# A second layer norm computed after the dispatch instead of before it, in a graph network with a mixture of experts

**Profile.** How to read it: one execution, slowest core, us unless ns; L and a number is a source line. 1 busy time by engine, 2 the same in 40 slices (tenths; PEclk the granted TensorE clock), 3 DMA queues, 4 the chain that set the end, 5 groups by cost and what they waited for, 6 DMA issues and landing times.

```text
span 547.9 us, 8416 instructions
## 1 busy us (share of the span) xinstructions
PE 488.1 (89%) x3123; PEld 411.9 (75%) x3123; DVE 400.3 (73%) x688; ACT 303.5 (55%) x588; POOL 220.4 (40%) x164
## 2 busy tenths in 40 slices
PE   2898988999999999999899706999999999999982
PEld 2666766888888888888687504889898989989772
DVE  6698689999888888862588631618786777878884
ACT  3566674454554455453477701938567595856610
POOL 4888118584444444334037750000414052140634
PEclk9999889999999999999899857999999999999977
DMA  8600029600000000000447866622447183553200
GB/s 220 143 2 1 0 87 317 203 1 1 0 1 1 1 0 2 1 0 1 174 121 167 202 147 203 148 78 77 119 138 204 51 262 75 179 154 115 77 18 15
DMA packets 43297, 50.75 MB, mean 93 GB/s; under 512 B 11433, under 2 KB 34968, under 8 KB 43256
## 3 DMA queue, kind: packets, MB, share of 16 engines
q1 hardware_dynamic: 30536, 40.60, 25.7%
q0 software_dynamic: 12144, 9.08, 7.3%
q10 hardware_dynamic: 576, 0.52, 0.4%
HBM read 29.79 MB, written 22.23 MB: 95 GB/s over the span
## 4 chain that ended last, share of the span: by engine, by line
PE 65%; DVE 11%; ACT 3%; issue 3%; DMA 2%; POOL 1%; POOLq 0%; DVEq 0%; ACTq 0%
PE PS L947 25%; PE PS L901 6%; PE PS L1129 5%; PE PS L1131 5%; PE PS L1130 5%; PE PS L1115 5%; PE PS L1117 5%; PE PS L1116 5%; DMA dispatched_rows<-XY,slot_i 2%; PE PS L1098 1%; ACT rT L746 1%; PE PS L981 1%; ACT XY L758 1%; POOL dispatched_rows L593 1%; DVE OHR L1299 1%
## 5 line engine op out<-in xcount | busy, mean ns | idle before, releaser
L947 PE MATMUL PS<-YS,A 125*125 125x512 f32 x625 | 160.4, 404 | 3.3 <-DVE XY L1341 1.9
L670 ACT ACTIVATE A<-PS 125x500 fp32r<-125x500 f32 (+1 forms) x175 | 90.3, 597 | 83.3 <-PE PS L901 83.2
L947 PEld LDWEIGHTS PS<-YS,A 125*125 125x125 f32 x625 | 112.1, 187 | 28.9 <-ACT A L670 3.8
L604 POOL DMA_INDIRECT out<-yb,tok_i x32 | 52.1, 1627 | 167.5 <-issue 90.8
L1544 DVE TENSOR_TENSOR hid_lo<-hid,hid_hi 128x492 fp32r<-128x492 f32 x64 | 42.6, 667 | 47.9 <-ACT hid_hi L801 47.8
L1129 PE MATMUL PS<-w_hi,hid_hi 128*123 128x256 f32 x256 | 74.5, 291 | 2.0 <-DVE hid_lo L1544 2.0
L796 ACT ACTIVATE hid<-PS,b1c 128x492 f32<-128x492 f32 x64 | 42.8, 670 | 57.0 <-PE PS L1117 48.1
L1131 PE MATMUL PS<-w_hi,hid_lo 128*123 128x256 f32 x256 | 73.1, 285 | 0.0
L1130 PE MATMUL PS<-w_lo,hid_hi 128*123 128x256 f32 x256 | 73.0, 285 | 0.0
L1299 DVE TENSOR_TENSOR OHV<-vT,lane_v 128x3150 bf16<-128x3150 bf16 x25 | 67.9, 2715 | 0.0
L556 POOL TENSOR_TENSOR acc<-acc,dev 125x512 f32<-125x512 f32 x23 | 32.0, 1392 | 78.2 <-ACT dev L707 78.1
(11 more groups left out here) (208 smaller groups left out, 845.7 us busy)
## 6 DMA issues: line engine op xcount, KB each, us to landing
raw<-in_L_ffn_w SPq DMA_DIRECT2D x16, 1024.0 KB, 7.1
dispatched_rows<-empty SPq DMA_DIRECT2D x8, 917.0 KB
tail<-dispatched_rows SPq DMA_DIRECT2D x8, 469.0 KB
R<-dispatched_rows SPq DMA_DIRECT2D x8, 448.0 KB
XY<-in_x SPq DMA_DIRECT2D x5, 560.0 KB
out<-XY SPq DMA_DIRECT2D x5, 448.0 KB
dispatched_rows<-empty SPq DMA_DIRECT2D x8, 90.1 KB
out<-yb,tok_i POOLq DMA_INDIRECT x32, 6.4
```

The source lines that it names most:

```text
L604: pool.indirect_dma_start(out=out, out_offset=bass.IndirectOffsetOnAxis(ap=tok_i[:, e % 2, j:j + 1], axis=0), in_=yb[:, e % 2, j, :], in_o ...
L670: act.activation(A[(t + 1) % 2][:, :, c[0] * CN:(c[0] + n) * CN].rearrange("p q (c w) -> p c q w", w=CN), PS[0:NP, count_bank(t, s), 0:n * ...
L947: mm = pe.matmul(o, A[(t + 1) % 2][:, q, :], YS[:, q].rearrange("p c d -> p (c d)"), start=(i == 0), stop=(i == NT - 1))
```

**Starting point.**

- median of 3 runs: 548.32 us (546.52 to 548.79)
- profiled execution: time: 549.7 us
- profiled execution: span of the core: 547.9 us
- granted TensorE clock, mean of the span: 0.956
- busy: PE, DVE, ACT, POOL: 488.1, 400.3, 303.5, 220.4 us
- PE busy from 350 to 390 us: 39.17 of 40 us
- PE busy from 450 to 510 us: 60.00 of 60 us
- DVE busy from 450 to 510 us: 44.62 of 60 us

**Reference program.**

```python
def _layernorm(x, axis=-1, eps=1e-05):
    m = jnp.mean(x, axis=axis, keepdims=True)
    v = jnp.var(x, axis=axis, keepdims=True)
    return (x - m) / jnp.sqrt(v + eps)
...
    logits = x @ gate_w + gate_b
    probs = jax.nn.softmax(logits, axis=-1)
    idx = jnp.argmax(probs, axis=-1)
    prb = jnp.take_along_axis(probs, idx[:, None], axis=1)[:, 0]
    one_hot = jax.nn.one_hot(idx, E, dtype=jnp.float32)
    pos = (jnp.cumsum(one_hot, axis=0) * one_hot).sum(-1).astype(jnp.int32) - 1
    kept = pos < C
    pos_safe = jnp.where(kept, pos, C)
    buf = jnp.zeros((E, C, D), dtype=h.dtype).at[idx, pos_safe].set(x, mode='drop')
    hmid = jax.nn.relu(jnp.einsum('ecd,edf->ecf', buf, w1) + b1[:, None, :])
    ybuf = jnp.einsum('ecf,efd->ecd', hmid, w2) + b2[:, None, :]
...
edge_index = jnp.stack([src, dst])
x = x + _L0_gnn_ref(_layernorm(x, axis=-1), edge_index, ...)
x = x + _L0_ffn_ref(_layernorm(x, axis=-1)[None], ...)[0]
```

**Change tried.** The dispatched row becomes 268 numbers: token number, mean, inverse deviation, logits, and the unnormed row. The logits are computed from the unnormed transposed rows with gate weights from which the column mean has been taken; VectorE then multiplies by the inverse deviation and adds the gate's bias, per group of tiles. ScalarE no longer normalises. Each expert's rows come in one load into one of three buffers, and VectorE normalises them there, in four instructions of 123x256, before TensorE turns them: for expert e+1 this stands in VectorE's program behind the low part of column block 6 of expert e. For the last expert, probabilities and token numbers are computed earlier.

```diff
-    TOK, LGT, RES = D, D + 4, D + 4 + NX
-    ROW = RES + D
+    ROW = D + 4 + NX + D
+    TOK, MEAN, RSTD, LGT, ROWX = 0, 1, 2, 4, 4 + NX
+    SENT = ROWX + D
...
-        R = p.place("R", [SP4, 2, 4, D])
-        tail = p.place("tail", [SP4, 2, 4, ROW - D])
+        G = p.place("G", [SP4, 3, 4, SENT])
+        normed = p.place("normed", [SP4, 4, D])
...
-            def load_rows(e, b):
-                rows_of = slots[bass.ds(e * SLOTS, SC), 0:D].rearrange("(p j) c -> p j c", j=4)
+            def load_rows(e):
+                rows_of = slots[bass.ds(e * SLOTS, SC), :].rearrange("(p j) c -> p j c", j=4)
                 for a, z in split(SP4, SSPLIT):
-                    sp.dma_start(R[a:z, b], rows_of[a:z]).then_inc(r_ld[b], 16)
-
-            def load_tail(e, b):
-                rows_of = slots[bass.ds(e * SLOTS, SC), D:ROW].rearrange("(p j) c -> p j c", j=4)
-                for a, z in split(SP4, SSPLIT):
-                    sp.dma_start(tail[a:z, b], rows_of[a:z]).then_inc(tail_ld[b], 16)
+                    sp.dma_start(G[a:z, e % 3], rows_of[a:z]).then_inc(r_ld[e % 3], 16)
 
             sp.wait_ge(sums_done, 1)
             weights(0, True)
...
                 for a, z in split(NP, NSPLIT):
                     sp.dma_start(ot[a:z, t0:t1, :], X[a:z, t0:t1, :]).then_inc(out_init, 16)
             sp.wait_ge(scattered, 16 * NT)
-            for b in range(2):
-                load_rows(b, b)
+            for e in range(2):
+                load_rows(e)
             weights(1)
-            for b in range(2):
-                load_tail(b, b)
-            sp.wait_ge(out_init, 32 * len(ROUTES))
+            load_rows(2)
             for e in range(2, NX):
-                sp.wait_ge(r_turned, KD * (e - 1))
-                load_rows(e, e % 2)
                 weights(e)
-                sp.wait_ge(y_ready, 4 * (e - 1))
-                load_tail(e, e % 2)
+                if e + 1 < NX:
+                    sp.wait_ge(rows_normed, 4 * (e - 1))
+                    sp.wait_ge(y_ready, 4 * (e - 1))
+                    load_rows(e + 1)
...
                 pool.wait_ge(slots_ready, n + 1)
-                pool.wait_ge(h2_ready, t1)
                 for t in range(t0, t1):
                     if t == 0:
                         pool.wait_ge(empties_stored, 32 * NX)
                     pool.indirect_dma_start(
                         out=slots, out_offset=bass.IndirectOffsetOnAxis(ap=slot_i[:, t:t + 1], axis=0),
-                        in_=XY[:, t, :], in_offset=None,
+                        in_=sent[:, t, :], in_offset=None,
...
-            def normalize(u):
-                act.wait_ge(nmr2_ready, u + 1)
-                for t in range(*PAIRS[u]):
-                    act.activation(Y[:, t, :], X[:, t, :], ACT.Identity, bias=nmr[:, t:t + 1],
-                                   scale=rstd[:, t:t + 1]).then_inc(h2_ready, 1)
-
-            def copy_h2T(u):
+                act.activation(std[:, t0:t1], sent[:, t0:t1, RSTD], ACT.Sqrt, bias=eps[0:NP, 0:1]).then_inc(std2_ready, 1)
+
+            def copy_xT(u):
                 n = PAIRS[u][1] - PAIRS[u][0]
-                act.wait_ge(h2_turned, u + 1)
+                act.wait_ge(xT_turned, u + 1)
                 if u >= 2:
                     act.wait_ge(logits_done, u - 1)
-                act.activation(hT[:, u % 2, 0:n], PS[:, H2_BANK, 0:n * KD * NP]
-                               .rearrange("p (i k n) -> p i k n", i=n, k=KD), ACT.Copy).then_inc(h2T_ready, 1)
+                act.activation(xT[:, u % 2, 0:n], PS[:, H2_BANK, 0:n * KD * NP]
+                               .rearrange("p (i k n) -> p i k n", i=n, k=KD), ACT.Copy).then_inc(xT_ready, 1)
             relu(0)
-            for i in range(NU + 2):
-                if i >= 2:
-                    copy_h2T(i - 2)
+            for i in range(NU + 1):
                 if i + 1 < NU:
                     relu(i + 1)
-                if 1 <= i <= NU:
-                    normalize(i - 1)
+                if i >= 1:
+                    copy_xT(i - 1)
                 if i < NU:
...
+                    if e == NX - 1 and f == 3:
+                        exponentials(e)
...
-            exponentials(NX - 1)
...
+            for k in range(KD):
+                pe.matmul(PS[:, R_BANK, D:D + NX], share[:], wg[:, k], start=(k == 0), stop=(k == KD - 1))
...
-            def turn_h2(u):
+            def turn_x2(u):
                 t0, t1 = PAIRS[u]
                 if u >= 1:
-                    pe.wait_ge(h2T_ready, u)
-                keep_clock(H2_BANK, 2)
-                pe.wait_ge(h2_ready, t1)
+                    pe.wait_ge(xT_ready, u)
+                keep_clock(H2_BANK, 1)
+                pe.wait_ge(x2_ready, u + 1)
                 for t in range(t0, t1):
                     for k in range(KD):
                         c = (t - t0) * KD + k
-                        mm = pe.transpose(PS[:, H2_BANK, c * NP:(c + 1) * NP], Y[:, t, k * 128:(k + 1) * 128], idn)
-                mm.then_inc(h2_turned, 1)
+                        mm = pe.transpose(PS[:, H2_BANK, c * NP:(c + 1) * NP], X[:, t, k * 128:(k + 1) * 128], idn)
+                mm.then_inc(xT_turned, 1)
...
             def turn_rows(e):
-                pe.wait_ge(r_ld[e % 2], 32 * (e // 2 + 1))
                 for k in range(KD):
                     for j in range(4):
-                        mm = pe.transpose(PS[:, k, j * SP4:(j + 1) * SP4], R[:, e % 2, j, k * 128:(k + 1) * 128],
+                        if k == 0:
+                            pe.wait_ge(rows_normed, 4 * e + j + 1)
+                        mm = pe.transpose(PS[:, k, j * SP4:(j + 1) * SP4], normed[:, j, k * 128:(k + 1) * 128],
                                           ident[0:SP4, 0:SP4])
                     mm.then_inc(r_turned, 1)
...
+                    dve.wait_ge(b1_ready, 1)
+                    dve.tensor_tensor(wg[:], wg[:], PS[:, R_BANK, D:D + NX].unsqueeze(1).to_broadcast([128, KD, NX]),
+                                      ALU.subtract).then_inc(gate_centered, 1)
...
             def layer_norms(u):
                 t0, t1 = PAIRS[u]
                 dve.wait_ge(std2_ready, u + 1)
-                link(dve.reciprocal(rstd[:, t0:t1], std[:, t0:t1]))
-                dve.scalar_tensor_tensor(out=nmr[:, t0:t1], in0=mv[:, t0:t1, 0], scalar=-1.0, in1=rstd[:, t0:t1],
-                                         op0=ALU.mult, op1=ALU.mult).then_inc(nmr2_ready, 1)
+                dve.reciprocal(sent[:, t0:t1, RSTD], std[:, t0:t1]).then_inc(rstd2_ready, 1)
...
+                dve.wait_ge(rstd2_ready, GROUP_PAIRS[n][1])
+                link(dve.tensor_tensor(work, logit, wide(sent[:, t0:t1, RSTD]), ALU.mult))
+                link(dve.tensor_tensor(work, work, gate_row[:].to_broadcast([NP, t1 - t0, NX]), ALU.add))
+                link(dve.tensor_reduce(best, work, AX_X, ALU.max))
+                link(dve.tensor_tensor(below, work, wide(best), ALU.subtract))
...
+            def norm_rows(e):
+                dve.wait_ge(r_ld[e % 3], 32 * (e // 3 + 1))
+                if e >= 1:
+                    dve.wait_ge(r_turned, KD * e)
+                for j in range(4):
+                    dve.tensor_scalar(normed[:, j], G[:, e % 3, j, ROWX:], G[:, e % 3, j, MEAN:MEAN + 1],
+                                      G[:, e % 3, j, RSTD:RSTD + 1], ALU.subtract, ALU.mult).then_inc(rows_normed, 1)
...
+            norm_rows(0)
...
+                    if f == KF - 2:
+                        norm_rows(e + 1)
...
+            probabilities(e)
+            tokens(e)
             for j in range(2, 4):
                 take_result(e - 1, j)
                 beyond(e - 1, j, j + 1)
                 finite(e - 1, j, j + 1)
-            probabilities(e)
-            tokens(e)
```

More of the change, by code:

```diff
@@ L101, in gnn_then_moe @@
     keys = nc.dram_tensor("edge_keys", (E,), F32).ap()
-    slots = nc.dram_tensor("dispatched_rows", (NX * SLOTS, ROW), F32).ap()
+    slots = nc.dram_tensor("dispatched_rows", (NX * SLOTS, SENT), F32).ap()
     with ExitStack() as ctx:
@@ L138, in gnn_then_moe @@
         Y = XY[:, :, 0:D]
-        X = XY[:, :, RES:ROW]
+        X = XY[:, :, ROW - D:ROW]
+        sent = XY[:, :, ROW - SENT:ROW]
         Z = Part("z", "z").place("Z", [NP, NT, D])
@@ L172, in gnn_then_moe @@
         OHW = p.place("OHW", [128, CHUNKS, CN], BF16)
-        b2raw = p.place("b2raw", [LO_AT + NX, D + NX])
+        b2raw = p.place("b2raw", [LO_AT + NX, D])
         p = Part("a", "a")
@@ L229, in gnn_then_moe @@
         rT = p.place("rT", [128, 2, 2, KD, NP])
-        hT = p.place("hT", [128, 2, 2, KD, NP])
+        xT = p.place("xT", [128, 2, 2, KD, NP])
         def w1_of(a):
@@ L236, in w2_of @@
             return a[:, KD * F:].rearrange("p (k d) -> p k d", k=KF)
-        empty = sb("empty", [SP4, 1, ROW])
+        empty = sb("empty", [SP4, 1, SENT])
         ident = sb("ident", [128, 128])
@@ L258, in gnn_then_moe @@
         bn = sb("bn", [128, 8, KD])
-        b2x = sb("b2x", [LO_AT + NX, D + NX], F32R)
```

(88 more changed lines are left out.)

**Outcome.** Run time went up by 6.0%.

The changed kernel took 587.31 us (median of 4 runs, 578.13 to 592.81), the kernel before 548.56 us (4 runs). The ratio is 1.0604, 95% interval 1.0531 to 1.0677: slower by about 33 us. Some executions of a kernel are slower than the rest: the profiled one took 590.27 us, with a span of 588.5 us, while the ratio rests on the two faster ones (578.13 and 584.34 us).

The account below looks back on a forecast made before the run. TensorE was taken to bound the expert stage. 548.3 - 3.5 (routing stage) - 2 (last scatter) - 0.7 (end) + 1.2 (normalising ahead of expert 0) + 13.5 (stalls) = 556.8 us; predicted 556.5 us, range 550.5 to 562.

Parts of the forecast that it names:

- the wait: Expert stage: TensorE's next work starts at 401.8 us instead of 399.6 us, a stall of about 2 us at seven experts.
- the price of the stall: Expert stage: stalls of about 2 us at seven experts, somewhat less at the first, add 13.5 us in all.
- The routing stage: Before the experts: ScalarE loses 13.6 us of normalising, but VectorE sets nearly the same pace, so only 3 to 4 us less.
- normalising ahead of expert 0: Between the last scatter and expert 0's first turn: VectorE's normalising of its rows adds 1.2 us.
- The scatter: End of the routing stage: the last scatter, 9.56 us to land, gets 2 us shorter with half the bytes per row.
- The end: End of the kernel: the last probabilities are computed earlier, which gives back 0.7 us.
- The rival: Routing stage: ScalarE paces it, most of 13.6 us is gained, 545 us; chance of faster by over 0.5%: 0.06.

**Why the prediction was right about the direction and wrong about the size.**

The prediction was 556.5 us, 550.5 to 562; the measured median is 587.31 us against 548.56 us before. The main cause is in the stage of the eight experts, 189.6 us instead of 157.3 us: TensorE waits at seven experts for rows that VectorE normalises too late, and its clock falls to half behind each wait.

**Main cause, the wait: right in kind.** The prediction said that TensorE, which bounds the expert stage, would stand still for about 2 us at each of seven experts, since VectorE normalises the next expert's rows only behind column block 6 while TensorE turns them right behind block 7. The trace shows seven waits of 1.1 to 2.1 us, 13.2 us in all. With the four normalising instructions moved to block 2 and nothing else changed, the kernel took 552.12 us, and the stage from the first turn of expert 0 to the last of expert 7 fell from 189.6 to 158.7 us, against 157.3 us before.

**The step that failed: the price of the stall.** It was set at 13.5 us for the stage and measured 32.3 us. One term was missing and one too small. (A filling matmul, below, only keeps TensorE busy; its result is not used.)

- The clock, 12.7 us, was not in the sum at all. Behind each wait TensorE's granted clock went to 0.50 for 3 to 7 us, with 10 or 11 matmuls in 2 us instead of 19. With nine filling matmuls in the place of each wait, the rows coming as late as ever, the clock stayed at 1.00 and the stage took 176.9 us instead of 189.6 us. The ratios of the whole kernels agree: 1.0359 instead of 1.0604 is about 13 us. The page "TensorE: Matmul & The Clock Gate" of the Trainium skill, section "What's actually happening", says that the gate sets the clock by how busy TensorE has been recently; by that rule filling the wait should keep the clock, and the run agrees. The prediction said that nothing else is there for TensorE to do during the stall; that was true, and it should have led to the clock row: the kernel before held 1.00 in this stage, and its TensorE was hardly ever idle there (155.37 of 157.30 us busy).
- The late rows themselves cost 19.6 us, or 2.8 us an expert, not 2 (about 1 us of the 19.6 us is filling that ran past the shortest wait, so the true split is nearer 18.6 and 13.7 us, an estimate). The waits alone were sized well: 13.2 us. On top came the turns, which spread over 1.72 us instead of 1.06 us, some 0.7 us at most experts, and 1.4 us that the normalising costs in this stage even where it stands early (158.7 against 157.3 us). By the prediction's own moments TensorE's next work came 2.2 us late (401.8 instead of 399.6 us), and the sum then used 2. The normalising instructions explain little of the difference: one took 0.407 us, not the 0.29 us of an instruction of the same size with one constant operand, but they overlap, and four in a row took 1.37 us where the prediction had 1.16 us.

**The routing stage: the sum was met once, by terms that missed.** The prediction took 3.5 us off the stage, 2 us off the last scatter, and put 1.2 us on for normalising ahead of expert 0, 4.3 us less in all. The stage's time went with the granted clock. Its program is the same in four of the profiled kernels, the changed one and those with the normalising early, left out, or its waits filled; from 268 us to the first turn they took 65.5 us at a mean granted clock of 0.77 (normalising early), 68.6 us at 0.68 (left out), 77.2 us at 0.54 (waits filled) and 76.8 us at 0.53 (the changed kernel), against 69.0 us before. In the profile of the changed kernel TensorE was at 0.50 from 277 to 320 us and busy 41.72 of 43 us, so that TensorE itself left little room in a stage where it had been busy 30.07 of 33 us before (277 to 310 us, at a clock of 1.00). That execution (590.27 us) and the one with the waits filled (576.87 us) took longer than their kernels' medians. For the executions of 578.13 and 584.34 us, from which the ratio comes, the estimate is 64.7 and 70.9 us (their spans less the other stages as profiled), so that about nothing of the 33 us was lost in this stage. A second filling matmul, which the kernel before had, didn't bring the clock back (585.64 us as the only edit against 587.31 us, and 551.95 us beside the early normalising against 552.12 us). What makes the clock fall in this stage of the new kernel is open.

**The scatter** was undersized: the last one took 2.87 us to land instead of 9.56 us, and the median of 25 fell from 9.3 to 3.9 us with half the bytes. With the early normalising it took 2.89 us, which is 6.7 us less. Yet it began at 325.45 us instead of 322.63 us, so that the way to it was 2.8 us longer where the prediction had 3.5 us less. That the whole came near the forecast in this one profile (3.5 against 4.3 us less) is luck: two errors of opposite sign. The first turn came 5.1 us behind the landing of the last scatter instead of 4.9 us (5.3 us in the changed kernel), and the eight turns took 1.4 us (1.1 us in the changed kernel) instead of 1.0 us. So the normalising ahead of expert 0 cost 0.5 to 0.7 us, not 1.2: it runs while TensorE still works through 14 filling matmuls, which stand ahead of the first turn in both kernels.

**The end** was to give back 0.7 us by earlier probabilities. From the last turn to the end it took 53.6 us before and 52.9 to 53.2 us in the four kernels that have the earlier probabilities but no idle wait at the turns: 0.4 to 0.7 us less, about as forecast. In the changed kernel it took 54.1 us, since the half clock behind the seventh wait falls into this stretch; with that wait filled it took 53.0 us.

**The rival** that the prediction named, a gain of most of the 13.6 us that ScalarE no longer spends, didn't come in any run: the shortest routing stage in a profile was 3.5 us shorter than before.

**The whole.** 7.8 + 19.6 + 12.7 + 0.5 = 40.6 us is the difference of the two profiled spans (588.5 and 547.9 us). The ratio gives about 33 us, and 19.6 + 12.7 + 0.5 = 32.8 us is that without the routing stage. By the ratios the late normalising costs 1.0604 - 1.0103 = 0.050 of 548 us, about 27 us, and 1.0% is left of the loss with it early. The profiled stages differ by 189.6 - 158.7 = 30.9 us; the two agree within the intervals of the ratios (0.7 and 0.8% either way).

**What to carry to other kernels.**

Work that is moved from behind a barrier to ahead of a bound engine's next instruction has to be ready when that engine gets there: compare, in the trace of before, the moment when the helper engine could end it with the moment when the bound engine needs it, and put it a few steps earlier where that fails. Price a new idle time of TensorE twice, once as the wait and once as the half clock that may follow it; here the second was 12.7 us beside 19.6 us. Where the wait can't be taken away, filling it gave the second part back here (571.13 us instead of 587.31 us).

**What the runs showed of the hardware.**

- After a wait of 1.1 to 2.1 us between stretches in which TensorE was busy without a break the granted clock went to 0.50 for 3 to 7 us, at all seven experts; it did not where the wait was filled. The Trainium skill's page "TensorE: Matmul & The Clock Gate", section "A second HAM failure mode: psum-queue depth-cycling", tells of a kernel in which short idle times between groups of matmuls make the clock go back and forth between its levels; the trace agrees, with 0.50 and 1.00 in turn at each expert.
- The half clock can hold while TensorE is busy. In the profiled execution of the changed kernel (590.27 us) it was at 0.50 in the routing stage in every window of 10 us from 280 to 320 us, with 9.50 to 9.74 of 10 us busy:

```profile
280.00:290.00 10.00, 9.74 (x49) 0.50 0.29 81
290.00:300.00 10.00, 9.74 (x48) 0.50 0.40 108
300.00:310.00 10.00, 9.74 (x49) 0.50 0.37 104
310.00:320.00 10.00, 9.50 (x46) 0.50 0.40 110
```

- With the same instructions, the kernel with the early normalising had the full clock up to 290 us, and it fell later:

```profile
280.00:290.00 10.00, 6.48 (x60) 1.00 0.51 129
290.00:300.00 10.00, 9.07 (x69) 0.83 0.60 156
300.00:310.00 10.00, 7.93 (x51) 0.77 0.52 125
```

- A VectorE instruction of 123x256 with two operands that differ by row took 0.407 us, one of the same size with a constant 0.29 us; four of the first kind in a row took 1.37 us, since they overlap.
- Rows of 1072 bytes instead of 2096 bytes took the scatter of one tile from 9.3 to 3.9 us until it had landed (medians of 25; 3.9 to 4.4 us in the kernels with the shorter rows).
